# A last convolution computed inside the next image's first attention, in one piece per region

### Which function is being tuned?

```python
x = x + _L0_conv_ref(_gn(x), ...)      # attention by regions, and a 3 x 3 depthwise term ("lepe")
x = x + _L1_conv_ref(_gn(x), ...)      # five steps of a stencil
x = x + _L2_conv_ref(_gn(x), ...)      # a second attention by regions
x = x + _L3_conv_ref(_gn(x), L3_conv_w)

def _L3_conv_ref(x, w):
    wb = jnp.sign(jnp.clip(w.astype(jnp.float16).astype(jnp.float32), -1.0, 1.0))
    return jax.lax.conv_general_dilated(x, wb, (1, 1), 'SAME', dimension_numbers=('NHWC', 'HWIO', 'NHWC'))
```

### What does the change do?

The convolution of an image is computed during the first attention of the next one, as 28 tiles of two image rows (120 columns of the padded image as the stationary operand, 256 output channels as the moving one). The input is added by matmuls with the identity into the same bank. A tile, or a whole 9-tap depthwise piece, stands after a region's scores and ahead of its first transpose; of the eight regions of a lap two have a depthwise piece, five a tile, and one nothing. ScalarE copies a tile out and starts its store itself. The copies of scores on ScalarE now stand ahead of the evacuations of transposed weights. The split into bf16 parts is done in seven spans by ScalarE and GpSimd. The new image is put into `att`, written to DRAM and read back into `res` after the last tile. For the first image the tiles are computed on zeros, into rows that are written again later; the convolution of the eighth image follows the loop over images.

```diff
@@ TensorE, first attention: region
                     for j in range(TILES):
                         score(r + 2, s, j)
+                if aside:
+                    for k in range(PIECES):
+                        aside(k)
                 for j in range(TILES):
                     turn(r, j)
...
-                    if j == 1 and ahead:
-                        lepe(*ahead)
@@ TensorE, first attention: lap
+                def aside(n):
+                    job = 2 + (2 + LAP_TILES) * i + n - 1
+                    if n <= 2:
+                        return lambda k: lepe(job, i + 1, n - 1, k)
+                    if n <= 2 + LAP_TILES and not (last and n > 5):
+                        t = n - 3
+                        return lambda k: pe_tile(pe, img, LAP_TILES * i + t, 7, k, job, SPANS if last else i + (2 if t < 3 else 3))
+                    return None
@@ TensorE: pe_layer3 goes, pe_tile and pe_last come
+        def pe_tile(pe, img, tile, b, k, job, spans):
+            o = bank[0:TILE, b, 0:C]
+            if k == 0:
+                pe.wait_ge(*side_evac.at(img, job))
+                pe.wait_ge(*third_made.at(img, spans))
                 pe.sem_inc(passed, 1)
+            for n in range(9 * k, 9 * k + 9):
+                part, t, q = n // (2 * TAPS), n // 2 % TAPS, n % 2
+                at = bass.ds((2 * tile + t // 3) * PITCH + t % 3, TILE)
+                x = xp[:, q, at, part] if part < 2 else third[q][:, at]
+                m = pe.matmul(o, lhsT=x, rhs=w3s[:, t, q, :], start=n == 0, stop=n == 6 * TAPS - 1)
+            if k == 0:
+                for y in range(2):
+                    for q in range(2):
+                        pe.matmul(bank[PITCH * y:PITCH * y + W, b, q:C:2], lhsT=res[:, q, bass.ds((2 * tile + y) * W, W)], rhs=ident, start=False, stop=False)
+            if k == PIECES - 1:
+                m.then_inc(side_mm.sem, 1)
+        def pe_last(pe):
+            for t in range(H // 2):
+                for k in range(PIECES):
+                    pe_tile(pe, B, t, 6 + t % 2, k, max(t - 1, 0), min((2 * t + 2) // 8 + 1, SPANS))
@@ ScalarE
+        def act_first(act, img, g):
...
+            act.activation(xrest, res[:, :, bass.ds(g * CHUNK, CHUNK)].rearrange("p q (y x) -> p q y x", x=W), ACT.Identity, bias=gc[:, 1:2], scale=gc[:, 0:1])
+            act.drain()
+            act.activation(xp_rows(g, 0), xrest, ACT.Copy).then_inc(first_made.sem, 1)
+        def act_tile(act, img, of, i, t, b, job):
+            s = t % 2
+            act.wait_ge(*side_mm.at(img, job + 1))
+            act.wait_ge(*y_out[s].at(img, 32 * ((3 - s) * i + t // 2)))
+            act.activation(tok[s][0:TILE], bank[0:TILE, b, 0:C], ACT.Copy).then_inc(side_evac.sem, 1)
+            act.wait_ge(*side_evac.at(img, job + 1))
+            act.sem_inc(passed, 1)
+            for y in range(2):
+                act.dma_start(out[of, bass.ds(2 * (LAP_TILES * i + t) + y, 1)].rearrange("y x c -> (y x) c"), tok[s][PITCH * y:PITCH * y + W]).then_inc(y_out[s].sem, 16)
@@ ScalarE, first attention: region
                 if not first:
                     evac(r - 1, TILES - 1)
-                    if not before_last:
-                        copy(r + 1, 1 - s, TILES - 1)
-                if not first and not second:
-                    out_evac(r - 2)
                 for j in range(TILES):
                     exps(r, s, j)
+                    if j == 0 and not first and not second:
+                        out_evac(r - 2)
+                    if j == 0 and aside:
+                        aside()
                     if j > 0:
-                        evac(r, j - 1)
                         if not last:
                             copy(r + 2, s, j - 1)
-
+                        evac(r, j - 1)
+                if not last:
+                    copy(r + 2, s, TILES - 1)
@@ SyncE
+        def sp_fetch(sp, img):
+            sp.wait_ge(*res_out.at(img, 32))
+            sp.wait_ge(*side_mm.at(img, JOBS))
             sp.sem_inc(passed, 1)
+            for q in range(2):
+                sp.dma_start(res[:, q], res_dram[:, q]).then_inc(res_in.sem, 16)
@@ VectorE, output of the first attention
+            if l == 0:
+                dve.wait_ge(*res_in.at(img, 32))
+                dve.sem_inc(passed, 1)
```

More of the change, by code:

```diff
@@ L39 @@
 LAPS = (REG0 - 1) // (2 * VS)
-SECOND_HALF = {1: range(0, 3), 2: range(3, 6), 3: range(6, 9)}
-FIRST_HALF = {4: range(0, 2), 5: range(2, 4), 6: range(4, 6), 7: range(6, 8), 8: range(8, 9)}
+LAP_TILES = 5
+PIECES = 6
+LEPE_PIECES = (range(0, 3), range(3, 5), range(5, 6), range(6, 7), range(7, 8), range(8, 9))
+SPANS = H // 8
+JOBS = 2 * R0 + H // 2
+SLOTS = (17, 11)
+PITCH = 64
+PX = (H + 2) * PITCH
+TILE = PITCH + W
 REMOVED = -1.0e30
@@ L241, in build_blocks, with part_rows, xp_rows @@
         assert top[0] <= base_attn - REG2 * TOPK
-        vp16 = vpad[:, 0:2 * PN].bitcast(BF16)
-        parts = [v.rearrange("p (q y x) -> p q y x", q=2, y=H + 2) for v in
-                 (vp16[:, 0:2 * PN], vp16[:, 2 * PN:4 * PN], att[:, :, :].rearrange("p a n -> p (a n)")[:, 0:PN].bitcast(BF16))]
+        xp = xflat.bitcast(BF16).rearrange("p (q n k) -> p q n k", q=2, k=2)
+        third = [v.bitcast(BF16) for v in (dg1[:, 0:PX // 2], vpad[:, 2 * PN:2 * PN + PX // 2])]
+        def part_rows(flat, g):
+            return flat.rearrange("p (y x) -> p y x", x=PITCH)[:, bass.ds(8 * g + 1, 8), 1:W + 1]
+        def xp_rows(g, k):
+            return xp[:, :, :, k].rearrange("p q (y x) -> p q y x", x=PITCH)[:, :, bass.ds(8 * g + 1, 8), 1:W + 1]
+        x_new = att
         w3raw = scratch[:, 0:TAPS * 2 * C]
@@ L319, in build_blocks @@
         gn_sqrt = stage("gn_sqrt", LAYERS)
-        gn_coef = stage("gn_coef", LAYERS)
-        xn_a = stage("xn_a", LAYERS)
-        xn_v = stage("xn_v", LAYERS)
+        gn_coef = stage("gn_coef", LAYERS - 1)
+        xn_a = stage("xn_a", LAYERS - 1)
+        xn_v = stage("xn_v", LAYERS - 1)
         res_done = stage("res_done", LAYERS, 1)
@@ L382, in build_blocks @@
         o_evac = stage("o_evac", REG0, 2)
-        lepe_mm = stage("lepe_mm", 2 * R0)
-        lepe_evac = stage("lepe_evac", 2 * R0, 1)
+        side_mm = stage("side_mm", JOBS)
+        side_evac = stage("side_evac", JOBS)
         hid_mm = stage("hid_mm", 1)
@@ L412, in build_blocks @@
         w3_made = stage("w3_made", 0)
[L413 to L416, removed]
+        first_made = stage("first_made", SPANS)
+        rest_made = stage("rest_made", SPANS)
+        second_made = stage("second_made", SPANS)
+        third_made = stage("third_made", SPANS, 1)
+        res_out = stage("res_out", 32)
+        res_in = stage("res_in", 32)
         diag_made = [stage(f"diag_made{k}", 1) for k in range(4)]
@@ L421, in build_blocks @@
         om_added = [stage(f"om_added{l}", 2 * NR[l], 4) for l in range(2)]
-        y_turned = stage("y_turned", 2 * CHUNKS, 3)
-        y_evac = stage("y_evac", 2 * CHUNKS, 4)
-        y_out = [stage(f"y_out{s}", 16 * (4 - s), 1) for s in range(2)]
+        y_out = [stage(f"y_out{s}", 32 * SLOTS[s], 1) for s in range(2)]
+        edges_made = stage("edges_made", 2)
         wraw = xnp[:, :, :, :].rearrange("p q y x -> p (q y x)")
@@ L533, in pool_gather2, with sp_spill @@
                     gather(VS * n + v, v, True)
[L535 to L543, removed]
-            sp.sem_inc(passed, 1)
-            sp.wait_ge(*y_out[1].at(img, 48))
+        def sp_spill(sp, img):
+            sp.wait_ge(*x_evac_a.at(img, CHUNKS))
+            sp.wait_ge(*x_evac_v.at(img, CHUNKS))
+            sp.sem_inc(passed, 1)
+            for q in range(2):
+                sp.dma_start(res_dram[:, q], x_new[:, q]).then_inc(res_out.sem, 16)
+        def sp_fetch(sp, img):
+            sp.wait_ge(*res_out.at(img, 32))
+            sp.wait_ge(*side_mm.at(img, JOBS))
             sp.sem_inc(passed, 1)
+            for q in range(2):
+                sp.dma_start(res[:, q], res_dram[:, q]).then_inc(res_in.sem, 16)
         def pe_gn(pe, img, n):
@@ L654, in turn_out, with lepe, region @@
                 pe.matmul(bank[:, 4, 2 * P:3 * P], lhsT=osb[:, :, :].rearrange("p j d -> p (j d)"), rhs=ident, start=False, stop=True).then_inc(o_turned.sem, 1)
[L656 to L660, removed]
+            def lepe(job, row, a, k):
+                if k == 0 and job > 0:
+                    pe.wait_ge(*side_evac.at(img, job))
+                    pe.sem_inc(passed, 1)
+                for t in LEPE_PIECES[k]:
                     m = pe.matmul(bank[:, 7, 0:BLK[0]], lhsT=diag[:, t, a, :], rhs=region_view(VP0[:, a, t // 3:t // 3 + H, t % 3:t % 3 + W], 0, row),
                                   start=t == 0, stop=t == TAPS - 1)
-                if taps[-1] == TAPS - 1:
-                    m.then_inc(lepe_mm.sem, 1)
-            def region(r, v, nth_next, nth, first=False, second=False, last=False, ahead=None):
+                if k == PIECES - 1:
+                    m.then_inc(side_mm.sem, 1)
```

(141 more changed lines are left out.)

104 lines of the change are left out of this document (51 added, 53 removed).

### What does the profiler show before the change?

One profiled execution on the slowest core, in us unless ns is written; L12 is line 12 of the kernel. 1 busy time (PEld: TensorE's weight loads), 2 busy tenths in 40 slices (PEclk: granted clock), 3 DMA queues, 4 the chain that ended last, 5 costly groups with the idle time before them and its releaser, 6 DMA issues. The chain is left out here.

```text
span 14828.8 us, 269362 instructions
## 1 busy us (share of the span) xinstructions
PE 11746.7 (79%) x75424; PEld 6898.2 (47%) x75424; DVE 9892.1 (67%) x27760; ACT 5304.2 (36%) x14563; POOL 4449.5 (30%) x5717
## 2 busy tenths in 40 slices
PE   6788787887778877788777887778877788777987
PEld 3455444554445544455444554445544455444554
DVE  5977359763597636976369763697536976279762
ACT  3632236322363224632246322462224622146221
POOL 1233312333123331243312433124331243312433
PEclk8789887898878978789887998879988799887998
DMA  2100411003110032100321003210132101321013
GB/s 72 50 6 17 100 58 51 4 20 98 60 50 2 27 91 61 50 1 27 92 60 49 1 29 90 62 47 1 33 87 62 46 1 35 85 64 44 1 39 84
DMA packets 1099250, 688.39 MB, mean 46 GB/s; under 512 B 583779, under 2 KB 1041651, under 8 KB 1098355
## 3 DMA queue, kind: packets, MB, share of 16 engines
q1 hardware_dynamic: 1032818, 574.39, 14.1%
q0 software_dynamic: 65536, 103.01, 2.4%
HBM read 496.89 MB, written 179.85 MB: 46 GB/s over the span
## 5 line engine op out<-in xcount | busy, mean ns | idle before, releaser
L1475 DVE MATCH_REPLACE8 scratch<-scratch 128x256 f32<-128x256 f32 x6272 | 2498.2, 412 | 0.0
L1471 DVE MAX8 scratch<-scratch 128x8 f32<-128x256 f32 x6272 | 2187.1, 413 | 171.0 <-ACT scratch L1053 170.7
L1686 POOL TENSOR_TENSOR scratch<-scratch 128x256 f32<-128x256 f32 x1568 | 1138.7, 726 | 3777.1 <-ACT scratch L1061 3777.1
L635 PE MATMUL bank<-mat,scratch 128*128 128x128 f32 x3136 | 863.8, 368 | 1209.8 <-POOL scratch L1686 1068.9
L661 PE MATMUL bank<-vpad,diag 128*128 (+1 forms) x2016 | 1429.9, 866 | 7.4 <-ACT scratch L972 7.4
L1630 DVE TENSOR_TENSOR scratch<-scratch,bank 128x2240 f32<-128x2240 f32 x448 | 1112.8, 2484 | 277.6 <-ACT scratch L1172 143.9
L635 PEld LDWEIGHTS bank<-mat,scratch 128*128 128x128 f32 x3136 | 434.4, 177 | 1839.1 <-issue 1385.1
L524 POOL DMA_DIRECT2D scratch<-v_dram x2048 | 1062.3, 519 | 738.8 <-issue 378.4
L1065 ACT ACTIVATE scratch<-bank 128x256 f32<-128x256 f32 x1568 | 599.5, 382 | 1159.3 <-PE bank L635 1112.5
L1307 DVE TENSOR_SCALAR scratch<-bank,bias 128x392 f32<-128x392 f32 (+1 forms) x360 | 231.9, 652 | 998.7 <-PE bank L596 990.3
L642 PE MATMUL bank<-scratch 128*64 128x32 f32 x12544 | 815.5, 258 | 88.0 <-ACT scratch L1065 61.7
(11 more groups left out here) (235 smaller groups left out, 23316.8 us busy)
## 6 DMA issues: line engine op xcount, KB each, us to landing
scratch<-k_dram SPq DMA_DIRECT2D x1568, 64.0 KB, 1.8
scratch<-v_dram SPq DMA_DIRECT2D x1568, 64.0 KB, 2.1
scratch<-v_dram POOLq DMA_DIRECT2D x2048, 49.0 KB, 2.3
scratch<-k_dram SPq DMA_DIRECT2D x1024, 49.0 KB, 2.1
diag_g<-k_dram SPq DMA_DIRECT2D x1024, 49.0 KB, 2.1
scratch<-in_x SPq DMA_DIRECT2D x63, 448.0 KB, 7.9
q_dram<-scratch SPq DMA_DIRECT2D x56, 448.0 KB, 2.5
k_dram<-scratch SPq DMA_DIRECT2D x56, 448.0 KB, 3.1
```

The source lines that it names most:

```text
L635: t = pe.transpose(bank[:, 4, c * P:(c + 1) * P], ee[:, j, c * P:(c + 1) * P], ident)
L1471: dve.max(best[:, s, j, 8 * k:8 * k + 8], src[:, j]).then_inc(step, 1)
L1475: dve.match_replace(rem[:, s, j], best[:, s, j, 8 * k:8 * k + 8], src[:, j], REMOVED).then_inc(step, 1)
L1686: pool.tensor_tensor(ee[:, j, :], ee[:, j, :], er[:, j, :], ALU.subtract).then_inc(kept.sem, 1)
```

### How fast was the old version?

| | us |
|---|---|
| time before, median of 3 runs (14829.07 to 14833.12) | 14832.74 |
| the profiled execution's own time | 14830.5 |
| its span | 14828.8 |
| TensorE busy (79% of the span) | 11746.7 |
| VectorE busy (67%) | 9892.1 |
| ScalarE busy (36%) | 5304.2 |
| GpSimd busy (30%) | 4449.5 |

### What was predicted before the run?

In the attention, pieces in series with ScalarE's chain were to set cycles of 14.7 to 15.5 us against 12.1. 14832.7 - 1140 won + 704 lost gave about 14400 us, 8 times in 10 between 14020 and 14720.

### Faster or slower?

Run time went up by 2.2%.

| | before | after |
|---|---|---|
| device time, median of 4 runs (us) | 14832.93 (14829.07 to 14842.16) | 15165.52 (15137.77 to 15180.54) |
| span of the profiled execution (us) | 14828.8 | 15178.9 |
| TensorE's mean granted clock | 0.84 | 0.839 |

The change made the kernel slower: the ratio is 1.0221, with a 95% interval of 1.0209 to 1.0233.

The account below looks back on a forecast made before the run.

Parts of the forecast that it names:

- about 169 us would leave the path of seven images: Between images: the next image starts about at the last square root, saving 7 x 169 us before the end's extra 45.
- the convolution left alone at the end: After the last image: the eighth convolution, 28 tiles of 7.4 us, takes some 210 us instead of 169.
- TensorE's idle time was no free room: First attention: TensorE, busy 438.48 of 607 us, looks idle, but ScalarE evacuates in program order and waits behind the piece.
- the term for the attention: First attention: the added work costs 65 to 115 us in each of eight, likeliest 88, or 704 us in all.
- a cycle of 7.3 us of other steps: Attention region with a piece: 5.2 us to the last evacuation plus 2.1 us to the next piece.
- a piece of 7.4 to 8.2 us: TensorE's added block in an attention region; with the 7.3 us beside it, a cycle of 14.7 to 15.5 us.
- a pace of 12.1 us: First attention before the change: the time one region has, against a forecast cycle of 14.7 to 15.5 us.
- give a part back: First attention: the empty eighth regions return part of the added time; no size of its own was given.
- The 5.2 us from the end of a piece to ScalarE's last evacuation: Attention region: third and fourth exponentials at 1.1 us each, with subtraction, transposes and copies behind them, some 5.2 us.
- The 2.1 us from there to the next piece: Attention region: the next piece waits for the first exponential and the evacuation of its bank, some 2.1 us.
- the way to slower: Attention: clock near 0.73, pieces of 10.5 us, 165 us more each, 15010 us; slower by over 0.2% had chance 0.09.
- the place ahead of the first transpose: Attention region: the whole piece there makes ScalarE wait for the transpose, with third and fourth exponentials only after; 7.98 us cited.

### Why was the prediction wrong?

The prediction was 14400 us, between 14020 and 14720, and faster; measured were 15165.52 us, slower.

The main cause of the measured outcome: each piece (a tile of the convolution, or a depthwise piece) stood in TensorE's program as one uncut block of 7.2 to 9.3 us, 8.16 in the mean, in series with 8.36 us of other steps of its region, so that a region with a piece took 16.5 us where VectorE needs 11.9. That added 186 us to each of eight attentions, 1490 us, against 1166 us won. With the same instructions, but each piece cut in six and spread behind the transposes of its region, the kernel took 13754.85 us and one attention 592.80 us instead of 772.30.

Point by point:

- That about 169 us would leave the path of seven images: right, 166.6 us.
- That the convolution left alone at the end would take some 210 us instead of 169: right as a sum, 208.4 us, but partly by luck. A tile was priced at 7.4 us and takes 6.63 us there, one behind the other; the first starts only 17.6 us after the last square root.
- That TensorE's idle time was no free room, because ScalarE goes in program order and would wait behind the piece: right. It waited 7.73 us, and VectorE 205.4 us in one attention.
- The step that failed is the size of the term for the attention: 65 to 115 us, likeliest 88, where 186 came. The prediction took a cycle of 7.3 us of other steps plus a piece of 7.4 to 8.2 us, against a pace of 12.1 us, and let the eighth region of each lap, which has no piece, give a part back. Measured over the eight attentions are 8.36 us of other steps, a piece of 8.16 us, a pace of 11.9 us, and nothing given back. By an estimate from these numbers, with 40 regions with a piece and the middle of the forecast cycles, the other steps account for some 42 of the missing 98 us, the piece for 14 and the pace for 8; the remaining 34 us or so are what the empty regions were to give back.
- The other steps were short for two reasons. The 5.2 us from the end of a piece to ScalarE's last evacuation were right for a region without a step of the split into bf16 parts, 5.25 us, but took 5.7 us in one with such a step, and between the two depthwise pieces of a lap, where ScalarE has more of the split to do, all other steps together took 9.7 us; the sum has no term for the split. The 2.1 us from there to the next piece were 2.6 and 2.9 us in two regions: TensorE also turns an earlier output and makes scores in them, at the lower clock, the scores in 1.16 us where they take 0.69 us in runs with a higher clock.
- The clock is a part of both terms. The prediction priced the piece from the old convolution stage, at a granted clock of 0.97, and set the low clock aside as the way to slower, with 165 us. The attention ran at 0.77. When 22 useless products in each region filled TensorE's waits, the clock rose to 0.96, each tile took 6.65 us instead of 7.98, the cycle in a region with a tile became 14.3 us, and the attention 700.70 us: 116 us of growth, the upper end of what had been forecast, and 72 us for the clock. The way to slower came near the measured time, 15010 us, but not by its price: it wanted pieces of 10.5 us.
- That the empty eighth regions would give a part back: wrong. The starts of VectorE's normalisation in the third lap of the second image's first attention are 16.2, 19.3, 16.7, 17.1, 15.2, 16.3, 16.5 and 11.9 us apart; an eighth region takes VectorE's own 11.9 us. VectorE's lead had been used up, since the score copies that it waits for stand behind the late exponentials.
- The reason that the prediction gave for the cost, the place ahead of the first transpose, was too narrow. Moving ScalarE's exponentials ahead of its evacuations took the kernel to 14357.75 us, so that chain was real: the same block behind a shorter chain costs less. But with the whole piece moved behind the second transpose, and ScalarE's order left alone, the kernel took 15132.54 us: in that place too the uncut block stood in series.

A row of the kernel before was misread as well. The prediction took it that a whole depthwise piece had stood ahead of a first transpose there, with a wait of 7.98 us for ScalarE. That piece stood behind the region's second transpose. All four exponentials of the region had been made by then (the last started at 3917.32 us), and the two exponentials behind the wait are the next region's first two. TensorE's timeline at that place in the kernel before (L635 is a transpose, L661 the depthwise piece):

```profile
3915.68 0.66 PE L635 MATMUL bank<-mat,scratch 128*128 128x128 f32 x2 [0.56 <-ACT scratch L1065]
...
3916.85 9.42 PE L661 MATMUL bank<-vpad,diag 128*128 128x448 f32 x18
3926.10 0.38 PE L635 MATMUL bank<-mat,scratch 128*128 128x128 f32 x2
```

So those rows gave the price of an exponential, 1.1 us, but not the order that was to come. The same stretch has a whole piece at 9.42 us, above the 7.4 to 8.2 us that were forecast.

Not settled: the parts of the clock and of the chain can't be separated exactly, as every edit of the order moves the clock too, and the useless products take TensorE's time themselves. 72 us for the clock and 116 us for the chain are what one kernel showed.

### What carries over to other kernels?

Idle time of an engine is not yet room for new work in one block: here TensorE's waits in a region with a tile were 0.5 to 1 us each, and a block of 8 us among them held up every engine that waits in program order behind it; the same work cut in six fitted. Price a block, and the steps beside it, at the clock that its surroundings get, not at that of a dense stage, and look at what the engine that sets the pace waits for, two regions on. Before work is moved into a shadow, write down the chain that the block joins and compare chain plus block with the pace: 8.36 + 8.16 against 11.9 us here.

### What was not expected of the hardware?

More work made the kernel faster: 22 products of 256 columns in each region, whose results nobody reads, raised the granted clock in the attention from 0.77 to 0.96 and took 577 us off the whole. In the changed kernel the clock goes, among waits of about 1 us, between its two levels, 1.2 and 2.4 GHz, within one and the same tile: in one of them 0.23 us for a product at its start and 0.13 us later on. The kernel with nearly all of the tiles' products left out had the lowest clock of all, 0.62. The Trainium skill, "TensorE: Matmul & The Clock Gate", section "A second HAM failure mode: psum-queue depth-cycling", tells of a kernel in which frequent short idle stretches between groups of matmuls make the clock gate go back and forth between two levels, so that the throughput suffers. The trace agrees: 0.77 with the waits, and 0.96 with the waits filled.
